# A decoder layer on eight cores: the order of calls behind the head, rewoven on four engines

**Profile.** One profiled execution on the slowest core, in us unless ns is written; L12 is line 12 of the kernel. 1 busy time (PEld: TensorE's weight loads), 2 busy tenths in 40 slices (PEclk: granted clock), 3 DMA queues, 4 the chain that ended last, 5 costly groups with the idle time before them and its releaser, 6 DMA issues.

```text
span 138.6 us, 3008 instructions; the slowest of 8 cores (137.5 to 138.6 us)
## 1 busy us (share of the span) xinstructions
PE 129.4 (93%) x1002; PEld 100.2 (72%) x1002; DVE 107.7 (78%) x314; ACT 77.8 (56%) x175; POOL 46.6 (34%) x73
## 2 busy tenths in 40 slices
PE   6989999999999779988899999999999999999990
PEld 2457797898896425455789677587898889888870
DVE  0659399989989898989799999588796777235982
ACT  3143998872675879765336876777254524444320
POOL 7303001200211166003013110388878645963000
PEclk9999999999999999999999999999999999999999
DMA  4899999920000000000000000000000000100102
GB/s 122 197 291 303 329 331 335 339 106 0 0 0 5 0 0 0 0 7 0 0 0 5 0 0 0 5 0 2 5 2 2 0 5 0 38 0 5 38 0 76
DMA packets 3678, 8.83 MB, mean 64 GB/s; under 512 B 560, under 2 KB 2224, under 8 KB 3664
## 3 DMA queue, kind: packets, MB, share of 16 engines
q1 hardware_dynamic: 3376, 8.41, 19.3%
q10 hardware_dynamic: 288, 0.23, 0.5%
HBM read 8.12 MB, written 0.52 MB: 62 GB/s over the span
## 4 chain that ended last, share of the span: by engine, by line
PE 73%; DVE 16%; ACT 5%; issue 3%; POOL 1%; DVEq 0%; ACTq 0%; POOLq 0%
PE bank_a L916 12%; PE bank_b L916 12%; PE bank_c L1256 10%; PE bank_b L945 5%; PE bank_d L1059 4%; PE bank_d L1256 3%; DVE mx L1707 3%; PE bank_a L945 3%; PE bank_b L1158 2%; PE bank_a L1158 2%; DVE work L1487 2%; DVE st L1524 2%; PE bank_d L985 2%; ACT work L702 1%; PE bank_c L945 1%
## 5 line engine op out<-in xcount | busy, mean ns | idle before, releaser
L461 POOL TENSOR_TENSOR work<-work 128x256 f16<-128x256 f32 x23 | 16.3, 718 | 20.5 <-ACT work L739 12.7
L1256 PE MATMUL bank_c<-wfd_h,work 128*128 128x256 f16 x84 | 17.6, 273 | 0.0
L454 POOL TENSOR_TENSOR work<-work 128x256 f32<-128x256 f32 x17 | 13.6, 815 | 9.6 <-ACT work L723 8.6
L739 ACT ACTIVATE work<-work 128x256 f16<-128x256 f32 x27 | 11.0, 413 | 8.2 <-PE bank_d L1256 3.1
L412 POOL TENSOR_TENSOR rs<-rs,power 128x1 f32<-128x1 f32 x12 | 6.8, 569 | 24.2 <-DVE rs L1534 24.2
L732 ACT ACTIVATE work<-bank_b 128x256 f32<-128x256 f32 x14 | 5.3, 381 | 11.1 <-PE bank_b L916 11.1
L916 PE MATMUL bank_b<-work,wfg_h 128*128 128x256 f16 x56 | 10.7, 273 | 0.8 <-ACT work L713 0.7
L1801 DVE SCALAR_TENSOR_TENSOR work<-work,bank_a 128x256 f32<-128x256 f32 x14 | 5.9, 420 | 6.3 <-ACT work L732 6.2
L916 PE MATMUL bank_a<-work,wfg_h 128*128 128x256 f16 x56 | 10.7, 273 | 0.0
L916 PE MATMUL bank_a<-work,wfu_h 128*128 128x256 f16 x56 | 10.7, 273 | 0.0
L916 PE MATMUL bank_b<-work,wfu_h 128*128 128x256 f16 x56 | 10.7, 273 | 0.0
(11 more groups left out here) (228 smaller groups left out, 367.5 us busy)
## 6 DMA issues: line engine op xcount, KB each, us to landing
stage<-in_wfg SPq DMA_DIRECT2D x2, 896.0 KB, 13.3
stage<-in_wfu SPq DMA_DIRECT2D x2, 896.0 KB, 14.8
stage<-in_wfd SPq DMA_DIRECT2D x2, 896.0 KB, 14.2
wqkv<-in_wqkv SPq DMA_DIRECT2D x2, 256.0 KB, 5.8
out_y<-x SPq DMA_DIRECT2D x4, 128.0 KB, 2.1
x_in<-in_x SPq DMA_DIRECT2D x3, 128.0 KB, 5.7
wgate<-in_wgate SPq DMA_DIRECT2D x1, 272.0 KB, 6.9
wqkv<-in_wqkv SPq DMA_DIRECT2D x2, 128.0 KB, 4.5
```

Source lines behind the costliest of these rows:

```text
L454: pool.tensor_tensor(ff_w[k % 2][i], src, wx[i], ALU.mult).then_inc(weighted.sem, 1)
L461: pool.tensor_tensor(hid_l[k % 2][i], hidden(i, k), hid_h[k % 2][i], ALU.subtract).then_inc(hid_low.sem, 1)
L739: act.activation(hid_h[k % 2][i], hidden(i, k), ACT.Copy).then_inc(hid_high.sem, 1)
L1256: ins = pe.matmul(down_columns(i, t), h[k % 2][i][:, tile(t)], w[:, k, :], start=first and (t == 0 or i == BLOCKS - 1), stop=last, skip_gr ...
```

**Timings so far.**

- time, median of 3 runs: 140.19 us (140.06 to 140.44)
- the profiled execution's own time: 140.38 us
- its span, slowest core: 138.6 us (all cores 137.5 to 138.6)
- TensorE busy: 129.4 us (93%), 1002 matmuls
- VectorE busy: 107.7 us (78%)
- ScalarE busy: 77.8 us (56%)
- GpSimd busy: 46.6 us (34%)
- chain that ended last: TensorE 73%, VectorE 16%, ScalarE 5%, issue 3%, GpSimd 1%
- granted TensorE clock: 0.997 to 1.000 on the eight cores

**Reference program.**

```python
x = x + mixer(layernorm(x))      # causal conv, gates, scan over time, group norms
x = x + cross_attention(layernorm(x), ctx, ctx)
x = x + experts(layernorm(x))    # 8 routed (top 2 of 8, 2 of 4 groups) and 1 shared
# mixer, with k, q, v = xn @ W.T, xc = silu(conv(xn)):
b   = sigmoid(xc @ Wig.T) * k / |k| * v
mem = scan(mem * sigmoid(xc @ Wg.T) + b)
out = (group_norm(group_norm(mem) * q / |q|) * sigmoid(xc @ Wog.T)) @ Wo.T
```

**Change tried.** Only the order of calls in the lists of TensorE, VectorE, ScalarE and GpSimd; no call is added or dropped, and the loads keep their order. In the core of the diff, from TensorE's list, then GpSimd's, ScalarE's and VectorE's:

```diff
             project_gamma(0, 0)
+            project_gamma(0, 1)
+            center_keys(0)
+            turn_keys(0)
             project_k(1, 1)
-            center_keys(0)
-            project_gamma(0, 1)
+            spread_keys(0)
             sum_queries(0)
             project_q(1, 0)
-            turn_keys(0)
-            spread_keys(0)
+            project_ig(1, 0)
             project_q(1, 1)
-            project_ig(1, 0)
...
             project_gamma(1, 1)
+            project_og(0, 0)
             center_out(0, 0)
...
             scores_by_row(0, 1)
             warm_mem(1, 1)
-            warm_mem(1, 1)
-            warm_mem(1, 1)
+            spread_mem(1)
+            warm_queries(1, 1)
             scores_by_row(0, 2)
...
             decay(0)
+            open_gate(0)
             decay(1)
-            open_gate(0)
...
+            keep_queries(0)
+            spread_decay()
+            keys_values(0)
+            first_tap(1, 0)
             halve_biases()
-            keep_queries(0)
+            scale_weights()
+            keep_x(1, 0)
             query_squares(0)
-            scale_weights()
-            widen_mask()
             key_squares(0)
...
             convolve(1, 0, 1)
+            keys_low(0)
             convolve(1, 0, 2)
...
             weight_low(0)
+            weight_low(1)
             convolve(1, 1, 3)
-            weight_low(1)
             scan_input(0, 0)
+            scan_input(0, 1)
             silu(1, 1)
-            scan_input(0, 1)
             scan(0, 0)
             scan(0, 1)
             weight_low(2)
+            weight_low(3)
             mem_root(0, 0)
...
-            weight_low(3)
+            gate_keys(1)
             key_root(1, 0)
-            query_eps(0)
+            key_root(1, 1)
+            key_root(1, 2)
+            keys_low(1)
             scale_mem(0, 0)
             scale_mem(0, 1)
...
             maxima(0, 5)
+            scale_mem(1, 0)
+            scale_mem(1, 1)
             maxima(0, 6)
             maxima(0, 7)
```

More of the change, by code:

```diff
@@ L500, in _ @@
             weigh(0, 5)
+            hidden_low(0, 5)
             weigh(0, 6)
-            hidden_low(0, 5)
             weigh(0, 7)
+            norm3_rstd(1, 0)
             hidden_low(0, 6)
             hidden_low(0, 7)
+            norm3_rstd(1, 1)
             weigh(0, 8)
-            norm3_rstd(1, 0)
-            norm3_rstd(1, 1)
+            weigh(0, 9)
             hidden_low(0, 8)
-            weigh(0, 9)
             weigh(0, 10)
             hidden_low(0, 9)
+            weigh(0, 11)
             hidden_low(0, 10)
-            weigh(0, 11)
+            weigh(0, 12)
             hidden_low(0, 11)
-            weigh(0, 12)
             weigh(0, 13)
@@ L525, in _ @@
             hidden_low(1, 3)
+            hidden_low(1, 4)
             weigh(1, 5)
-            hidden_low(1, 4)
             hidden_low(1, 5)
@@ L771, in _ @@
             weight_high(1)
+            weight_high(2)
             decay_gate(0, 1)
             conv_activation(1, 1)
+            weight_high(3)
             keys_transposed(0)
-            weight_high(2)
-            keys_values(1)
             mem_squares(0, 0)
+            keep_queries(1)
             mem_squares(0, 1)
+            key_squares(1)
             input_gate(1, 0)
-            key_squares(1)
-            keep_queries(1)
             query_squares(1)
             input_gate(1, 1)
-            weight_high(3)
+            keys_values(1)
+            weight_high(4)
+            weight_high(5)
+            decay_gate(1, 0)
             out_squares(0, 0)
             out_squares(0, 1)
-            decay_gate(1, 0)
-            decay_gate(1, 1)
+            weight_high(6)
             keep_out(0, 0)
             keep_out(0, 1)
+            widen_keys(1)
             output_gate(0, 0)
             output_gate(0, 1)
-            widen_keys(1)
             keep_keys(1)
+            decay_gate(1, 1)
             keys_again(0)
@@ L798, in _ @@
             mem_squares(1, 1)
-            weight_high(4)
+            weight_high(7)
+            router_high()
             queries_high(0, 0)
-            weight_high(5)
             queries_high(0, 1)
-            widen_mem(1)
             output_gate(1, 0)
             output_gate(1, 1)
-            weight_high(6)
+            widen_mem(1)
             maxima_transposed(0, 0)
@@ L809, in _ @@
             exps(0, 1)
-            weight_high(7)
             exps(0, 2)
@@ L816, in _ @@
             values_out(0, 0)
+            values_out(0, 1)
             exps(0, 6)
-            values_out(0, 1)
             exps(0, 7)
             values_out(0, 2)
+            values_out(0, 3)
             out_squares(1, 0)
-            values_out(0, 3)
+            out_squares(1, 1)
             keep_out(1, 0)
-            out_squares(1, 1)
-            keep_out(1, 1)
             weight_high(8)
@@ L828, in _ @@
             widen_out(1)
+            keep_out(1, 1)
             expert_tanh(0, 0)
@@ L831, in _ @@
             router_exp(0)
+            weight_high(9)
             expert_high(0, 0)
             expert_tanh(0, 2)
-            weight_high(9)
             expert_tanh(0, 3)
             queries_high(1, 0)
+            expert_high(0, 1)
             expert_tanh(0, 4)
-            expert_high(0, 1)
             queries_high(1, 1)
@@ L850, in _ @@
             exps(1, 3)
-            expert_tanh(0, 8)
+            weight_high(11)
             maxima_transposed(1, 1)
+            values_out(1, 0)
             weights_spread(0)
@@ L855, in _ @@
             exps(1, 5)
-            values_out(1, 0)
+            values_out(1, 1)
+            expert_tanh(0, 8)
+            exps(1, 6)
             expert_high(0, 3)
-            exps(1, 6)
             expert_high(0, 4)
-            values_out(1, 1)
+            exps(1, 7)
+            values_out(1, 2)
             expert_tanh(0, 9)
-            exps(1, 7)
+            values_out(1, 3)
             expert_high(0, 5)
-            values_out(1, 2)
-            weight_high(11)
-            values_out(1, 3)
+            expert_high(0, 6)
             expert_tanh(0, 10)
-            expert_high(0, 6)
             expert_high(0, 7)
@@ L871, in _ @@
             expert_high(0, 8)
-            expert_tanh(0, 12)
             h_transposed(1)
             expert_high(0, 9)
+            expert_tanh(0, 12)
+            expert_high(0, 10)
+            expert_high(0, 11)
+            router_exp(1)
             expert_tanh(0, 13)
-            expert_high(0, 10)
             expert_tanh(1, 0)
-            router_exp(1)
-            expert_high(0, 11)
             expert_tanh(1, 1)
@@ L887, in _ @@
             expert_tanh(1, 4)
+            expert_tanh(1, 5)
             expert_high(1, 2)
-            expert_tanh(1, 5)
             weights_spread(1)
@@ L893, in _ @@
             expert_tanh(1, 6)
+            expert_tanh(1, 7)
             expert_high(1, 5)
-            expert_tanh(1, 7)
             expert_tanh(1, 8)
@@ L1319, in _ @@
             spread_out(0)
+            warm_keys(1, 1)
             spread_keys(1)
@@ L1330, in _ @@
             warm_gate(0, 1)
+            warm_scan(1, 1)
+            warm_mem(1, 1)
             warm_gate(0, 1)
             scores_by_row(0, 0)
-            warm_scan(1, 1)
             turn_queries(0, 1)
             project_og(1, 1)
-            warm_product(1, 1)
+            warm_mem(1, 1)
             scores_by_row(0, 1)
             warm_mem(1, 1)
-            warm_mem(1, 1)
-            warm_mem(1, 1)
+            spread_mem(1)
+            warm_queries(1, 1)
             scores_by_row(0, 2)
@@ L1346, in _ @@
             scores_by_column(0, 2)
-            spread_mem(1)
             scores_by_column(0, 3)
+            warm_product(1, 1)
             turn_maxima(0, 1)
@@ L1357, in _ @@
             turn_values(0, 0)
-            center_out(1, 0)
             values(0, 3)
             turn_values(0, 1)
+            center_out(1, 0)
             center_out(1, 1)
+            sum_out(1, 0)
             warm_h(0, 1)
-            sum_out(1, 0)
             sum_out(1, 1)
+            warm_h(0, 1)
             warm_gate(1, 1)
-            warm_queries(1, 1)
-            warm_h(0, 1)
             warm_queries(1, 1)
@@ L1372, in _ @@
             gate_up(0, 0)
+            router_logits(0)
             spread_out(1)
             gate_up(0, 1)
-            router_logits(0)
             project_out(1)
@@ L1393, in _ @@
             gate_up(0, 7)
+            scores_by_column(1, 2)
             scores_by_row(1, 3)
-            scores_by_column(1, 2)
             scores_by_column(1, 3)
@@ L1407, in _ @@
             turn_values(1, 0)
-            down(0, 3)
             values(1, 2)
             values(1, 3)
-            gate_up(0, 10)
+            down(0, 3)
             down(0, 4)
@@ L1414, in _ @@
             down(0, 5)
+            gate_up(0, 10)
             gate_up(0, 11)
-            gate_up(0, 12)
             down(0, 6)
             down(0, 7)
+            gate_up(0, 12)
```

(150 more changed lines are left out.)

24 lines of the change are left out of this document (7 added, 17 removed).

**After the run.** Change in run time: -0.32%.

| | before | after |
|---|---|---|
| time, median | 140.41 us (139.91 to 140.92) | 139.98 us |
| ratio to before | | 0.9968, 95% interval 0.9956 to 0.9981 |
| profiled execution: its own time | 140.38 us | 140.24 us |
| its span, slowest core | 138.6 us | 138.4 us |
| TensorE busy | 129.4 us | 129.5 us |

The kernel became faster by 0.32% (0.19 to 0.44), that is by 0.4 to 0.5 us. The times of before and after come from alternating runs of both, so before has a median a little above the one shown ahead of the prediction.

A forecast was written before the change was run, and what follows sets the result against it. The prediction took VectorE (16 to 54 us) and then TensorE (from 76 us) to bound the kernel. Gains of 0.1, 0.4 and 0.2 less 0.3 made 0.4 us less, 139.8 us, 8 times in 10 within 138.6 to 141.0.

The forecast's parts named there:

- the head: Block 0's key spreading starts near 22 us, not 23.73; its reader stays behind two weight splits on VectorE: 0.1 us gained.
- a memory scaling leaving the attention chain: Block 1's memory scaling at 60.26 us on VectorE moves into idle time before the last maxima: net 0.4 us gained.
- filled idle time: VectorE's idle time before block 0's out scaling (0.61 us) gets filled: 0.2 us gained.
- a delay in the head: Block 1's key gating and low keys run ahead of block 0's memory scaling on VectorE: 0.3 us lost.
- The bound: VectorE is the packed engine between 16 and 54 us; matmuls fill TensorE from 76 us on.
- Maxima sooner: Block 0's attention maxima starting earlier through the head's new order; the prediction counted 0.1 us for the head.
- The rival: Block 1's pieces delay block 0's memory scaling and later steps, expert calls stall TensorE: 141.0 us; slower by over 0.3%: 0.28.

**Why the total came as predicted, though the terms did not.**

The kernel is faster by 0.32% (0.19 to 0.44), 0.43 us between the medians, and 0.4 us was predicted. But the predicted sum was 0.1 for the head, 0.4 for a memory scaling leaving the attention chain, 0.2 for filled idle time, less 0.3 for a delay in the head, and none of the four reached the end as a term of its own. The total is right by luck. A gain over 0.3% was given 0.44; the interval leaves open whether it is over 0.3%.

**The main cause** has two parts, both in block 0's attention, and neither was in the prediction: a weight split stood between ScalarE's exponentials, and idle time on TensorE let its clock fall in about half of the executions.

- At full clock, 0.27 us (the median core takes 120.75 us from its first input gate matmul to its last residual, 121.02 before). The largest term is a weight split of 1.06 us on ScalarE, which stood between block 0's second and third exponential and moved to idle time 10 us ahead. With that call alone put back into the changed kernel the same stretch took 121.08 us, 0.33 us more. With it moved alone in the old kernel only 0.18 us came; by the rows, TensorE's spreading of block 1's memory norms, which the change also takes out of there, was then next in line. Putting that spreading back into the changed kernel, with the two scalings that read it, cost 0.11 us at full clock.
- The clock. The old order leaves TensorE 0.70 us idle before block 0's third row scores; in 18 of 34 timed executions some core's mean granted clock was under 0.99, and those took 140.85 us in the mean against 140.18. The changed kernel had it in 0 of 18. With that spreading alone moved into the gap of the old kernel it was 0 of 12, beside 6 of 16 for the kernel before, at the same length of every stage; with it put back in the changed kernel each of six executions had it and the time rose to 142.53 us. The worth of this part depends on how often the old order falls: 0.35 us in the mean in one comparison, 0.14 in another. The difference between the medians leaves about 0.16 us to it beside the 0.27. The clocks of the old kernel's executions in that comparison are not on record, so this share is a difference and not a count. It fits that the old kernel's executions without a fall have means of 140.18 and 140.23 us in two later comparisons and the changed kernel one of 139.96, which is 0.22 to 0.27 us less.

**The bound** (VectorE the packed engine from 16 to 54 us, TensorE full from 76 us on). The second half held: the expert stage went from 69.21 to 69.16 us. The first half named the wrong engine for the head. The chain of waits runs on TensorE alone from 14.14 us to block 0's out scaling near 38.7 in both kernels, and VectorE waited for it there (0.61 us before, 0.53 after). And the stretch in which the gain was made, 52 to 59 us, where the chain passes through ScalarE's exponentials and the split, has no term in the sum.

**The head** (key spreading near 22 us, its reader held by two weight splits on VectorE, 0.1 us in all). The rows named came as said: the spreading started at 22.21 instead of 23.73, and the scan input at 24.61 instead of 24.72. The 0.1 us did not reach the attention: the head took 32.68 us, 32.69 before, as TensorE does the same work there in another order, without idle time. With the head's new order alone the kernel took 140.54 us (ratio 0.9988, 0.9968 to 1.0009), 32.70 us of it in the head. "Maxima sooner" did not come about.

**The scaling out of the attention chain** (0.4 us). Failed. The two memory scalings take 0.86 us where 0.56 us were idle, so the last maxima ended 0.13 us later; and with the scaling gone, VectorE idled 0.44 us before the second normalisation, waiting for TensorE's transposes. That stage shrank by 0.21 us, and only 0.09 of it is VectorE's: from the second transposes to the normalisation it took 0.78 us before and 0.69 after. The other 0.12 us is that the transposes start sooner. They do so because block 1's first centring (two matmuls of 0.60 us together at 59.26 in the old kernel's TensorE timeline) no longer stands ahead of the last values they need; this follows from the order of the rows and was not tried by itself.

**The filled idle time and the delay in the head** (0.2 less 0.3). Both about zero: the idle time before the out scaling went from 0.61 to 0.53 us, and the calls put ahead of block 0's memory scaling delayed it from 31.54 to 32.16, but TensorE, which sets the pace there, had other work ahead of the centring that follows, and out scaling began at 38.63, not 38.76.

**What was given back**, also without a term in the prediction. The new order runs the third norm's statistics of one tile behind the second normalisation instead of in the idle time ahead of it, and that stage grew from 2.90 to 3.22 us. With that one call moved ahead the stage took 3.02 us and the kernel 139.89 us (ratio to before 0.9957, 0.9936 to 0.9977), 120.57 us from the first input gate matmul on.

**The rival** (block 1's pieces of 1.2 us holding each later step, small stalls in TensorE, 141.0 us) had its first step in the trace, a scaling delayed by 0.62 us, and ended there: the out scaling was not late, and the expert stage had no stalls to show (69.16 us, 69.21 before).

On the clock, the Trainium skill's page "TensorE: Matmul & The Clock Gate", in "What's actually happening", says that the clock has only two levels and that the moment it changes varies from run to run, the gate not being tied to the kernel's start. The traces agree with the levels (1.00, and 0.50 for a window of 2 us), and the 18 of 34 executions fit the second. Its section "A second HAM failure mode: psum-queue depth-cycling" tells of a kernel whose TensorE idled so often and briefly between groups of matmuls that the clock went back and forth; the old order here fits that, with idle pieces of 0.23 to 0.70 us between 46 and 52 us.

**What to carry to other kernels.**

A reordering of a packed kernel is priced at the stage where one engine's chain is alone on the path, here the exponentials: look for long calls of side work between its short links before counting what starts sooner in the head, where a packed engine swallows the lead. When a variant's trace and its time disagree, compare the granted clock of each core over all timed executions, as one profiled execution may not contain the event that sets the mean. Idle pieces on TensorE are best filled with work that has to be done anyway; moving such work out again can cost more than the order gains: here the time rose from 139.98 to 142.53 us, with 0.91 us idle in its place.

**What the runs showed of the hardware.**

- The clock fell without any idle piece of TensorE over 0.91 us near: it went to its lower level behind idle pieces of 0.43, 0.30, 0.70 and 0.23 us between short matmuls in about half of the executions, and with 0.47, 0.91 and 0.23 us in all six; with 0.47, 0.20 and 0.23 us it never did (41 executions of three kernels), nor with 0.43, 0.30, 0.26 and 0.23 us (12 of a fourth). In the profiled execution of the old order that caught it, the fall cost its core 1.03 us (5.60 us to the first value transposes, 4.57 on the others).
- The eight cores' timelines agree to 0.02 us in almost every stage, behind a start that differs by up to 1 us with the landing of the inputs. So stage lengths resolve 0.05 us where the times of a dozen runs resolve about 0.3 us.
- GpSimd's decay call took 1.70 us at 23.57 in the profile of before and 0.89 us at 24.28 in that of after, on the same data: before it ran beside a weight split of 1.21 us on VectorE, which reads two tiles in SBUF; after, beside one convolution tap of 0.47 us, which does too, and two scan inputs, which read PSUM. The Trainium skill's page "GPSIMD Engine Reference", in "Specifications", says that it shares its SBUF interfaces with VectorE and contends with instructions of two SBUF inputs; the two rows fit that, no run tried it, and the scan behind the call moved by 0.19 us only.
